# Graph attention: products that nobody reads, at four places of a batch

### What is the reference?

```python
h = (x @ W).reshape(N, HEADS, F_HEAD)
e = jax.nn.leaky_relu(a_src[src] + a_dst[dst], NEG_SLOPE)
e_max = jax.ops.segment_max(e, dst, num_segments=N)
e_exp = jnp.exp(e - e_max[dst])
denom = jax.ops.segment_sum(e_exp, dst, num_segments=N)
msgs = (e_exp / denom[dst])[:, :, None] * h[src]
out = jax.ops.segment_sum(msgs, dst, num_segments=N)
```

### Which lines change?

At four places of a batch, 26 products of the identity matrix, its bytes read as bf16, are added: 128 rows, 248 columns each. They write the columns 264 to 511 of the four aggregation banks, which nothing reads. Each group waits first on a count of adds: the one of the aggregation that follows it, or, for the last group, that of the next batch's first aggregation.

```diff
+            filler = ident32[:, :].bitcast(BF16)
+
+            def keep_busy(n, u, times):
+
+                pe.wait_ge(added, 16 * n + u + 1)
+                for _ in range(times):
+                    nc.tensor.matmul(bank[4 + u % 4][:, 2 * P + H:4 * P], filler[:, 0:P], filler[:, 0:2 * P - H], start=True, stop=True)
+
...
                 blks = blocks_of(n + 2) if left > 2 else None
+                keep_busy(n, 0, 8)
                 aggregate(n, r, 0)
                 if ahead:
                     turn_ends(n + 1)
                 aggregate(n, r, 1)
                 aggregate(n, r, 2)
                 if ahead:
+                    keep_busy(n, 3, 8)
                     turn_carried(n + 1)
                 for u in range(3, 6):
                     aggregate(n, r, u)
                 if ahead:
+                    keep_busy(n, 6, 6)
                     turn_max(n + 1)
...
                 for u in range(12, 16):
                     aggregate(n, r, u)
                 if ahead:
+                    keep_busy(n + 1, 0, 4)
                     factor_of_first(n + 1)
```

### What does the profiler show before the change?

How to read it: one execution, slowest core, us unless ns; L and a number is a source line. 1 busy time by engine, 2 the same in 40 slices (tenths; PEclk the granted TensorE clock), 3 DMA queues, 4 the chain that set the end, 5 groups by cost and what they waited for, 6 DMA issues and landing times. The chain is left out here.

```text
span 4539.8 us, 48626 instructions
## 1 busy us (share of the span) xinstructions
PE 3709.5 (82%) x11150; PEld 2100.9 (46%) x11150; DVE 2579.5 (57%) x5471; ACT 1279.1 (28%) x2543; POOL 2632.0 (58%) x2650
## 2 busy tenths in 40 slices
PE   6899899899999999978888888875566666666663
PEld 2444444355555555533333333333455555555552
DVE  7668666144444444454444444446377777776677
ACT  2553333222222222210000000002345554555452
POOL 1000000177777777777777777777676667666662
PEclk9999999899999999975555556557677777777776
DMA  6233233466666666663333333342444434444453
GB/s 196 108 141 146 109 140 133 175 201 207 203 206 203 207 203 207 202 114 102 101 101 102 99 101 102 101 95 50 135 122 118 117 113 121 118 119 112 121 114 89
DMA packets 244697, 618.94 MB, mean 136 GB/s; under 512 B 55093, under 2 KB 107465, under 8 KB 244546
## 3 DMA queue, kind: packets, MB, share of 16 engines
q0 software_dynamic: 119808, 330.72, 28.2%
q1 hardware_dynamic: 124738, 286.52, 17.5%
HBM read 388.98 MB, written 228.06 MB: 136 GB/s over the span
## 5 line engine op out<-in xcount | busy, mean ns | idle before, releaser
L521 POOL DMA_INDIRECT arena<-table,sidx x1664 | 1654.6, 994 | 1397.9 <-DMA table<-wreg 870.0
L820 PE MATMUL bank<-arena 128*128 128x257 f32 x3328 | 1364.0, 528 | 203.4 <-DMA arena<-table,sidx 111.7
L820 PEld LDWEIGHTS bank<-arena 128*128 128x128 f32 x3328 | 716.6, 243 | 953.9 <-issue 447.0
L811 PE MATMUL bank<-wreg,hT 128*128 128x512 f32 x1568 | 743.3, 596 | 9.8 <-ACT hT L635 9.8
L758 PE MATMUL bank<-wreg,hT 128*128 128x512 f32 x1568 | 703.5, 602 | 18.3 <-ACT wreg L582 17.8
L1227 DVE TENSOR_TENSOR arena<-arena,bank 128x257 f32 x832 | 352.1, 423 | 642.4 <-PE bank L820 580.1
L1227 DVE TENSOR_TENSOR wreg<-wreg,bank 128x257 f32 x832 | 352.1, 423 | 531.4 <-PE bank L820 485.5
L1364 DVE TENSOR_TENSOR arena<-arena,bank 128x264 f32 x832 | 356.4, 428 | 207.6 <-PE bank L904 98.2
L758 PEld LDWEIGHTS bank<-wreg,hT 128*128 128x128 f32 x1568 | 299.2, 194 | 356.8 <-issue 353.1
L641 ACT COPY wreg<-bank 128x512 f32<-128x512 f32 x392 | 229.8, 586 | 794.1 <-PE bank L811 794.1
L811 PEld LDWEIGHTS bank<-wreg,hT 128*128 128x128 f32 x1568 | 294.5, 190 | 235.5 <-issue 188.1
(11 more groups left out here) (190 smaller groups left out, 3223.9 us busy)
## 6 DMA issues: line engine op xcount, KB each, us to landing
table<-wreg SPq DMA_DIRECT2D x392, 512.0 KB, 3.1
arena<-table,sidx POOLq DMA_INDIRECT x1664, 2.8
wreg<-locd SPq DMA_DIRECT2D x52, 512.0 KB
hTd<-hT SPq DMA_DIRECT2D x49, 128.0 KB, 2.6
xin<-hTd SPq DMA_DIRECT2D x49, 128.0 KB, 3.0
xr<-in_x SPq DMA_DIRECT2D x6, 896.0 KB, 11.1
wreg<-segd SPq DMA_DIRECT2D x52, 96.5 KB
arena<-gtab,sidx POOLq DMA_INDIRECT x288, 2.8
```

The lines of the kernel that those rows point to most:

```text
L521: pool.indirect_dma_start(rows[:, t % 16, 0:D], None, table[s], bass.IndirectOffsetOnAxis(sidx[s][:, t:t + 1], 0)).then_inc(gathered[t % 1 ...
L811: mm = nc.tensor.matmul(bank[g % 2][:, :], hT[:, 0, c, :], wrel[:, 2 * g:2 * g + 2, c, :], start=(c == 0), stop=(c == 1))
L820: nc.tensor.matmul(bank[4 + u % 4][:, 0:DA], oh[:, u, :], rows[:, u, 0:DA], start=True, stop=True).then_inc(agg_done, 1)
```

### What were the times without the change?

| | |
|---|---|
| time, median of 3 | 4538.35 us (4537.78 to 4540.2) |
| the profiled execution | 4541.64 us, span 4539.8 us |
| busy, TensorE products | 3709.5 us (82%) |
| busy, VectorE | 2579.5 us (57%) |
| busy, ScalarE | 1279.1 us (28%) |
| busy, GpSimd | 2632.0 us (58%) |
| mean granted TensorE clock | 0.804 of full speed |

### Faster or slower?

New time over old: 1.0121, so slower.

The changed kernel takes 4590.81 us (median of 4 runs, 4583.8 to 4608.1) against 4538.07 us before (4537.37 to 4540.2): a ratio of 1.0121, with a 95% interval of 1.0089 to 1.0153. It is slower by about 53 us. The profiled execution has a span of 4582.0 us against 4539.8 us.

A forecast was written before the change was run, and what follows sets the result against it. VectorE, nearly gapless in a batch, was taken to set the pace of the attention loop. A cost of 38 us less a gain of 34 us made a wash, 4542 us, with a range of 4508 to 4572 us.

The forecast's parts named there:

- Products cost or save only where VectorE waits for TensorE: Attention loop, 52 batches of 16 tiles: VectorE nearly gapless, so TensorE products matter only where VectorE waits for them.
- The gain: Three aggregations after the turn of the maxima, 2.85 us at halved clock, 1.50 at full; about half of 50 batches, 34 us.
- The cost of the eight products ahead of the first aggregation: Behind the register loads, up to 1.7 us; VectorE's add starts up to 1.0 us later; 25 to 50 us over 50 batches.
- The other three places cost about nothing: The remaining groups stand in waits for VectorE of 1.6, 1.3 and 0.8 us, so they cost about nothing.
- Products in the gaps should bring the clock back earlier: TensorE's clock falls in each batch; products in its gaps should return it earlier, the ground for winning 34 us.
- The stated way to the slower side: Clock still late in most batches, first eight products cost their full 1.0 us and more: about 4590 us; slower had 0.37.

### Why was the prediction wrong: the clock was won too early and lost again?

The forecast was a wash at 4542 us, with 4508 to 4572 as its range; measured were 4590.81 us, against 4538.07 before. The main cause is a second fall of TensorE's clock. Ahead of the turn of the maxima, the third place of the change, TensorE waits 2.7 us for VectorE with only the six new products to do, 0.81 us of work: the thin stretch. In 7 of 50 batches the granted clock went back to 0.50 just behind it, the dense rest of the batch ran at half speed, and these batches took 29.1 to 31.8 us in place of 23.9, together 47.4 us more. The proof is the run in which that stretch was filled with 14 products in place of 6: 4539.97 us and no long batch. With none there, it was 4618.6 us and 19 long batches. The sum of the forecast, in which a gain and a cost of about the same size cancel, came out for the 43 ordinary batches, 23.92 us against 23.87 before; the second fall was no term of it.

Point by point:

- *Products cost or save only where VectorE waits for TensorE.* Right, and it is what made the second fall dear, though VectorE was less gapless than said: it was busy for 838.1 of 1186.0 us of the loop before (3254 to 4440 us). In an ordinary batch VectorE sets the pace of the dense rest: TensorE takes 8.2 us at the full clock. In a batch of 30.1 us the same products took 14.8 us (3557.56 to 3572.38), and VectorE waited 7.5 us for TensorE in six waits.
- *The gain: batches in which the clock returned late lose 1.35 us less, 25 x 1.35 = 34 us.* Right in kind and in size, where the clock is held. Without the eight products ahead of the first aggregation and with 14 in place of 6 ahead of the turn of the maxima, batches fell from 23.87 to 23.15 us, 36 us over 50, and the kernel took 4502.15 us.
- *The cost of the eight products ahead of the first aggregation, 25 to 50 us.* Right. They stand behind the register loads, whose 3.55 us gap stayed (3.45 us), they took 1.81 us at half the clock (estimated: up to 1.7), and VectorE's second add waited 0.98 us for its aggregation (estimated: up to 1.0). Removing them, with the clock held by 14 products at the third place, gave 37.8 us. Most of the gap is the register loads: in the 51st batch before, which has none, it is 1.11 us, so that 16 block numbers took 2.44 to 3.55 us, 0.15 to 0.22 us each. The Trainium skill, page "Runtime: NRT & Kernel Launch", section "Instruction fetch mechanics", puts a register load of the kind that the runtime adds at about 200 ns per register. The loads here are the kernel's own, and their 0.15 to 0.22 us are near that.
- *The other three places cost about nothing.* True of their own time: the turn of the maxima still waited 0.34 us for VectorE even behind 14 products. But it weighed only their own time, and not what the clock does behind the third place when six products are too few.
- *The step that failed: "Products in the gaps should bring the clock back earlier", taken to mean that it then stays.* The clock did come back earlier, after about 7 us and not 10 or more as in most batches before. But before the change it was still halved in the thin stretch or came back in it (0.86 over 3626.4 to 3627.6 us, with no product in that stretch) in 49 of 50 batches, so there was no full clock for that stretch to take away. After the change the clock was full ahead of the stretch, and in 7 batches the stretch took it. The forecast looked at when the clock returns and not at the next place where it could fall. The trace before had the warning: in the first batch the clock was at 1.00 through that wait, then at 0.50 over 3265.0 to 3273.0 us, and the batch took 28.6 us in place of 23.87; in five more it came back early and fell again behind an earlier wait, the one for the carried maxima.
- *The stated way to the slower side* had the time, 4590 us, with another mechanism, a clock that returns late. The traces show the contrary, an early return and a second fall, so the number agreed by chance.

The Trainium skill, page "TensorE: Matmul & The Clock Gate", section "A second HAM failure mode: psum-queue depth-cycling", tells of another kernel, in which short idle times between groups of products make the clock swing between its two levels. By that rule the thin stretch is a danger once the clock is full, and the runs with 0, 6 and 14 products ahead of the turn of the maxima agree: 19, 7 and 0 long batches.

What stays open: why 7 batches of 50 and not others. In six of the seven the clock was back 8.2 to 8.4 us after the turn of the source terms and in 39 of the 43 others 8.4 us or later, but four batches in which it was back at 7.6 to 8.1 us did not lose it again, so the time of the return alone does not decide. The repeated runs of the changed kernel, 4583.8, 4583.8, 4597.8 and 4608.1 us, would fit another two to four long batches in the slower ones, but only one of them was traced. With either of the first two groups left out, the clock still came back early in most or all ordinary batches; what the least is that does so was not tried.

### What carries over to other kernels?

In this kernel, products that only keep TensorE's clock up had to fill the thin stretch between the place where the clock returns and the end of the dense work, and not only the gap where it falls: 18, 20 or 26 of them made it slower as long as one 2.7 us stretch had 0.81 us of work or less, and 14 in that stretch gave the loss back. Look for every such stretch before adding any. Put the products where TensorE waits for another engine anyway: ahead of the turn of the maxima they were free (ordinary batches took 23.92 us with 6 and with 14), behind the register loads eight of them cost 0.76 us per batch. Read the distances from batch to batch, not only the mean: a mean of 24.9 us was 43 batches of 23.9 and 7 of about 30.7.

### What did the runs show of the hardware?

Unbroken work did not by itself bring the clock back. In one long batch TensorE had 16.10 us of work in 16.10 us and its clock stayed at 0.50 all through. It came back only in the next batch, after the first group of products, the first aggregations and part of the second group. The stretches after, from there on:

```profile
3519.80:3522.50 2.70, 0.48 (x2) 0.19 (x1) 0.81 (x2) 0.00 (x0) 2.16 (x2) 0.50 0.33 86
3522.50:3527.20 4.70, 4.62 (x16) 3.22 (x17) 3.32 (x7) 1.46 (x6) 1.07 (x2) 0.50 0.23 66
3528.00:3543.00 15.00, 12.23 (x78) 9.81 (x75) 11.21 (x30) 9.89 (x17) 10.48 (x10) 1.00 0.42 122
```

By the Trainium skill, page "TensorE: Matmul & The Clock Gate", section "What's actually happening", activity releases the halved clock. Here 16.10 us of records without a gap did not. The long stretch differs from the later one in that two groups of eight look-ups of 8 columns stand in it; whether they are the reason was not tried. Not every dense stretch was like that: with no products ahead of the turn of the maxima the clock came back within the dense rest in 15 of the 19 long batches (0.75 on average over 3650.0 to 3663.0 us in one of them).
